# A two-layer Perceiver block: layer norms interleaved over tiles, row maxima from centred rows, one convolution tap on another engine

### What does this kernel compute?

```
def _layernorm(x, axis=-1, eps=1e-05):
    m = jnp.mean(x, axis=axis, keepdims=True)
    v = jnp.var(x, axis=axis, keepdims=True)
    return (x - m) / jnp.sqrt(v + eps)

x = x + _L0_xattn_ref(_layernorm(x), ctx_1024, mask, ...)   # attention over 8192 rows
x = x + _L0_attn_ref(_layernorm(x), ...)                    # retention scan, gate
x = x + _L0_ffn_ref(_layernorm(x), ...)                     # gated FFN on quantised values
x = x + _L1_xattn_ref(_layernorm(x), ctx_1024, ...)         # best row of 8192, then attention
x = x + _L1_attn_ref(_layernorm(x), ...)                    # Mamba-2: projection, convolution, scan
x = x + _L1_ffn_ref(_layernorm(x), ...)                     # FFN with quantised rows and a convolution
```

```
out = b[None, None, :]
for k in range(K):                                  # K = 4
    out = out + xp[:, k:k + L, :] * w[:, k][None, None, :]
xBC = jax.nn.silu(out)
```

### Which lines change?

In `add_and_norm`, which takes the place of the loops at the end of s1, s2 and s3, VectorE adds a tile and takes its statistics, and only then scales the tile before it. In s5's `quantise_row_tile` the row is centred, its largest magnitude is taken from the centred row, and the reciprocal of the deviation is multiplied into the scale afterwards. The convolution's first tap goes from VectorE to GpSimd. The fills and the order of the turns are not touched.

```diff
@@ -211,6 +212,24 @@
             dve.wait_ge(ln_steps, 2 * n)
             return dve.tensor_scalar(XN[:, t, :], X[:, t, :], MV[:, t, 0:1], RSTD[:, t:t + 1],
                                      ALU.subtract, ALU.mult)
+
+        STATS_STEP = (1, 2, 4, 6)
+        ROOT_STEP = (3, 5, 7, 8)
+
+        def add_and_norm(dve, stage, finished, scale=None):
+
+            for t in range(NT + 1):
+                if t < NT:
+                    add_tile(dve, stage, t, scale=scale)
+                    dve.bn_stats(STATS[:, t, :], X[:, t, :]).then_inc(ln_steps, 1)
+                    dve.wait_ge(ln_steps, 2 * NT * (stage + 1) + STATS_STEP[t])
+                    dve.bn_aggr(MV[:, t, :], STATS[:, t, :]).then_inc(ln_var, 1)
+                if t:
+                    dve.wait_ge(ln_std, NT * (stage + 1) + t)
+                    dve.reciprocal(RSTD[:, t - 1:t], STD[:, t - 1:t]).then_inc(ln_steps, 1)
+                    dve.wait_ge(ln_steps, 2 * NT * (stage + 1) + ROOT_STEP[t - 1])
+                    finished(t - 1, dve.tensor_scalar(XN[:, t - 1, :], X[:, t - 1, :], MV[:, t - 1, 0:1],
+                                                      RSTD[:, t - 1:t], ALU.subtract, ALU.mult))
 
         def norm_act(act, stage):
             for t in range(NT):
@@ -926,11 +945,14 @@
                                               op0=ALU.mult, op1=ALU.mult))
                 dve.scalar_tensor_tensor(out=Y[:, e, :], in0=Y[:, e, :], scalar=LNB[:, e:e + 1], in1=GATE[:, e, :],
                                          op0=ALU.add, op1=ALU.mult).then_inc(s1_mod, 1)
-            for t in range(NT):
-                add_tile(dve, 1, t)
-                link(norm_tile(dve, 2, t))
+
+            def row_magnitude(t, ins):
+
+                link(ins)
                 dve.tensor_reduce(TILE_MAG[:, 0, t:t + 1], XN[:, t, :], AX.X, ALU.max,
                                   apply_absolute_value=True).then_inc(s2_tmag, 1)
+
+            add_and_norm(dve, 1, row_magnitude)
 
         def s1_pe(pe):
             pe.wait_ge(s1_w_lo, 5)
@@ -1260,9 +1282,7 @@
                 dve.wait_ge(s2_sg_r, SLICES + g + 1)
                 dve.scalar_tensor_tensor(out=HID_LO[:, g, :], in0=GT[:, g, :], scalar=ROUND, in1=HID_HI[:, g, :],
                                          op0=ALU.subtract, op1=ALU.subtract).then_inc(s2_hid, 1)
-            for t in range(NT):
-                add_tile(dve, 2, t, scale=HUNIT)
-                norm_tile(dve, 3, t).then_inc(ln_xn, 1)
+            add_and_norm(dve, 2, lambda t, ins: ins.then_inc(ln_xn, 1), scale=HUNIT)
 
         def s2_pe(pe):
             fill(pe, 0, 28)
@@ -1681,9 +1701,7 @@
             for g in range(GROUPS - 1):
                 weighted(g)
             weighted_last(GROUPS - 1)
-            for t in range(NT):
-                add_tile(dve, 3, t, scale=1.0 / W_UP)
-                norm_tile(dve, 4, t).then_inc(ln_xn, 1)
+            add_and_norm(dve, 3, lambda t, ins: ins.then_inc(ln_xn, 1), scale=1.0 / W_UP)
 
         def s3_pe(pe):
             pe.wait_ge(w_in[3], 64)
@@ -1958,6 +1976,11 @@
                     link(ins)
                 else:
                     ins.then_inc(pool_marks, 1)
+            pool.wait_ge(small_in, 8 * 16)
+            for g in range(CVT):
+                pool.wait_ge(s4_conv_in, g + 1)
+                pool.tensor_scalar(CV[:, g, :], XBC[:, g, 0:N], CONVW[:, g, 0:1], CONVB[:, g:g + 1],
+                                   ALU.mult, ALU.add).then_inc(pool_marks, 1)
             pool.wait_ge(act_marks, ACT_MARK["s4_ela"])
             for q in range(NT):
                 if q < NT - 1:
@@ -2081,8 +2104,7 @@
             dve.wait_ge(pool_marks, POOL_MARK["s4_pad"])
             for g in range(CVT):
                 dve.wait_ge(s4_conv_in, g + 1)
-                link(dve.tensor_scalar(CV[:, g, :], XBC[:, g, 0:N], CONVW[:, g, 0:1], CONVB[:, g:g + 1],
-                                       ALU.mult, ALU.add))
+                dve.wait_ge(pool_marks, POOL_MARK[f"s4_tap{g}"])
                 for k in range(1, 4):
                     ins = dve.scalar_tensor_tensor(out=CV[:, g, :], in0=XBC[:, g, k:k + N], scalar=CONVW[:, g, k:k + 1],
                                                    in1=CV[:, g, :], op0=ALU.mult, op1=ALU.add)
@@ -2340,11 +2362,20 @@
 
         def quantise_row_tile(dve, link, t):
 
-            link(norm_tile(dve, 5, t))
-            link(dve.tensor_reduce(XCL[:, t:t + 1], XN[:, t, :], AX.X, ALU.max, apply_absolute_value=True))
-            link(dve.tensor_scalar(XCL[:, t:t + 1], XCL[:, t:t + 1], 1e-5, None, ALU.max))
+            n = NT * 5 + t + 1
+            dve.bn_stats(STATS[:, t, :], X[:, t, :]).then_inc(ln_steps, 1)
+            dve.wait_ge(ln_steps, 2 * n - 1)
+            dve.bn_aggr(MV[:, t, :], STATS[:, t, :]).then_inc(ln_var, 1)
+            dve.wait_ge(ln_var, n)
+            link(dve.tensor_scalar(XN[:, t, :], X[:, t, :], MV[:, t, 0:1], None, ALU.subtract))
+            link.note(dve.tensor_reduce(XCL[:, t:t + 1], XN[:, t, :], AX.X, ALU.max, apply_absolute_value=True))
+            dve.wait_ge(ln_std, n)
+            dve.reciprocal(RSTD[:, t:t + 1], STD[:, t:t + 1]).then_inc(ln_steps, 1)
+            dve.wait_ge(ln_steps, 2 * n)
+            link.wait()
+            link(dve.tensor_scalar(XCL[:, t:t + 1], XCL[:, t:t + 1], RSTD[:, t:t + 1], 1e-5, ALU.mult, ALU.max))
             link(dve.reciprocal(XSC[:, t:t + 1], XCL[:, t:t + 1]))
-            link(dve.tensor_scalar(XSC[:, t:t + 1], XSC[:, t:t + 1], 127.0, None, ALU.mult))
+            link(dve.tensor_scalar(XSC[:, t:t + 1], XSC[:, t:t + 1], 127.0, RSTD[:, t:t + 1], ALU.mult, ALU.mult))
             link(dve.tensor_scalar(XN[:, t, :], XN[:, t, :], XSC[:, t:t + 1], ROUND, ALU.mult, ALU.add))
             link(dve.tensor_scalar(XUNIT[:, t:t + 1], XCL[:, t:t + 1], 1.0 / 127.0, None, ALU.mult))
             dve.tensor_scalar(XN[:, t, :], XN[:, t, :], ROUND, XUNIT[:, t:t + 1], ALU.subtract, ALU.mult).then_inc(ln_xn, 1)
```

More of the change, by code:

```diff
@@ L169, in marks @@
             return {name: n + 1 for n, name in enumerate(names)}
+        TAPS = [f"s4_tap{g}" for g in range(CVT)]
         PE_MARK = marks("s0_turned", "s0_spread", "s0_close", "s0_den", "s1_mean", "s1_var", "s1_spread", "s3_sums0", "s3_sums1", "s3_sums2", "s3_sums3", "s4_dt_psum", "s4_sums", "s5_scale_psum")
@@ L174, in perceiver_kernel @@
         ACT_MARK = marks("s1_std", "s3_mks_hi", "s3_wc_up", "s3_wc_hi", "s4_softplus", "s4_ela", "s4_std_early", "s4_std_last")
-        POOL_MARK = marks("s0_primed", "const_ready", "s1_wall", "s3_primed", "s3_iota", "s3_ones", "s3_wc", "s4_pad", "s4_select", "s4_wout")
+        POOL_MARK = marks("s0_primed", "const_ready", "s1_wall", "s3_primed", "s3_iota", "s3_ones", "s3_wc", "s4_pad", "s4_select", *TAPS, "s4_wout")
         pe_marks = sem("pe_marks")
```

### What does the profiler show before the change?

The page is one execution under the profiler, slowest core; times in us unless marked ns, Lnnn a source line. Parts: engine busy times, 40 slices in busy tenths (PEclk is TensorE's granted clock), DMA queues, the critical chain, the costliest instruction groups (busy, mean ns, idle before and its releaser), DMA issues.

```text
span 1104.6 us, 14650 instructions
## 1 busy us (share of the span) xinstructions
PE 1025.6 (93%) x4907; PEld 481.3 (44%) x4907; DVE 821.7 (74%) x1186; ACT 495.0 (45%) x739; POOL 405.3 (37%) x218
## 2 busy tenths in 40 slices
PE   7999999999999989999839999999988889888997
PEld 3444444444444444544314444444452234465453
DVE  5566666799999558585974479999957777476897
ACT  2255555566666627415774211101036725356164
POOL 4287787400000363100002086776426740084003
PEclk9999999999999999999959999999999999999999
DMA  6146454623434056402010235435310020000001
GB/s 233 66 154 192 157 183 161 218 95 111 170 142 144 17 211 247 173 3 94 1 44 33 98 136 211 177 154 210 80 39 1 1 79 1 1 2 1 2 1 39
DMA packets 41831, 112.65 MB, mean 102 GB/s; under 512 B 4512, under 2 KB 15296, under 8 KB 35648
## 3 DMA queue, kind: packets, MB, share of 16 engines
q1 hardware_dynamic: 38592, 101.13, 26.1%
q10 hardware_dynamic: 2880, 9.96, 2.7%
q0 software_dynamic: 320, 1.05, 0.3%
HBM read 103.18 MB, written 7.34 MB: 100 GB/s over the span
## 4 chain that ended last, share of the span: by engine, by line
PE 69%; DVE 18%; ACT 5%; issue 3%; DMA 3%; POOL 1%; DVEq 0%; SPq 0%; ACTq 0%; POOLq 0%
PE PS L767 5%; PE PS L768 5%; PE PS L769 5%; PE PS L798 5%; PE PS L800 5%; PE PS L799 5%; PE PS L1709 5%; PE PS L1711 5%; PE PS L1710 5%; PE PS L249 3%; PE PS L251 3%; PE PS L250 3%; DVE arena L2087 2%; DMA arena<-in_w 2%; DVE arena L1632 2%
## 5 line engine op out<-in xcount | busy, mean ns | idle before, releaser
L798 PE MATMUL PS<-arena 128*128 128x512 f16 x256 | 97.0, 379 | 2.4 <-DVE arena L689 1.3
L767 PE MATMUL PS<-arena 128*128 128x512 f16 x256 | 97.0, 379 | 2.0 <-DVE arena L616 2.0
L1709 PE MATMUL PS<-arena 128*128 128x512 f16 x256 | 97.0, 379 | 1.8 <-DVE arena L1555 1.8
L768 PE MATMUL PS<-arena 128*128 128x512 f16 x256 | 97.0, 379 | 0.0
L769 PE MATMUL PS<-arena 128*128 128x512 f16 x256 | 97.0, 379 | 0.0
L1710 PE MATMUL PS<-arena 128*128 128x512 f16 x256 | 97.0, 379 | 0.0
L1711 PE MATMUL PS<-arena 128*128 128x512 f16 x256 | 97.0, 379 | 0.0
L800 PE MATMUL PS<-arena 128*128 128x512 f16 x256 | 97.0, 379 | 0.0
L799 PE MATMUL PS<-arena 128*128 128x512 f16 x256 | 97.0, 379 | 0.0
L623 DVE TENSOR_TENSOR arena<-PS,arena 128x512 f32<-128x512 f32 x64 | 43.6, 681 | 58.0 <-ACT arena L547 58.0
L481 POOL TENSOR_TENSOR arena<-arena 128x2048 f16<-128x2048 f32 x16 | 66.0, 4127 | 38.4 <-ACT arena L540 38.1
(11 more groups left out here) (381 smaller groups left out, 2437.1 us busy)
## 6 DMA issues: line engine op xcount, KB each, us to landing
arena<-in_ctxT SPq DMA_DIRECT2D x32, 1024.0 KB, 6.2
arena<-in_ctx SPq DMA_DIRECT2D x16, 1024.0 KB, 5.3
arena<-in_w ACTq DMA_DIRECT2D x8, 1024.0 KB, 5.4
arena<-in_w SPq DMA_DIRECT2D x8, 1024.0 KB, 6.6
XN<-in_ffnGU SPq DMA_DIRECT2D x16, 384.0 KB, 3.4
XN<-in_WinT SPq DMA_DIRECT2D x16, 290.0 KB, 5.0
gu_hi<-arena SPq DMA_DIRECT2D x16, 192.0 KB, 3.5
gu_lo<-arena SPq DMA_DIRECT2D x16, 192.0 KB, 3.4
```

Of the source, the lines that this page charges most:

```text
L767: pe.matmul(bank, CHI[:, b, e, cols], QHI[:, e, :], start=(e == 0), stop=False)
L768: pe.matmul(bank, CHI[:, b, e, cols], QLO[:, e, :], start=False, stop=False)
L798: pe.matmul(PS[:, t, :], PHI[:, j, cols], CHI[:, b, j, :], start=False, stop=False)
L1709: pe.matmul(bank, QHI3[:, e, cols], CHI3[:, b, e, :], start=(e == 0), stop=False)
```

### How fast was the old version?

| what | value |
|---|---|
| median of 3 runs | 1110.4 us (1108.04 to 1111.61) |
| profiled execution, its own time | 1106.35 us |
| span in the profile | 1104.6 us |
| TensorE (PE) busy | 1025.6 us, 93% |
| VectorE (DVE) busy | 821.7 us, 74% |
| ScalarE (ACT) busy | 495.0 us, 45% |
| GpSimd (POOL) busy | 405.3 us, 37% |
| chain that ended last | PE 69%, DVE 18%, ACT 5%, issue 3%, DMA 3%, POOL 1% |

### What was predicted before the run?

TensorE was taken to set the pace wherever it has matmuls, waiting for VectorE where the change acts. Terms of -2.7, +2.0, +0.5, -0.6 and -1.0 summed to -1.8 us, giving 1108.6 us, range 1105.8 to 1111.6.

### Did it help?

New time over old: 0.9958, so close to no change.

The changed kernel took 1105.05 us (median of 5, 1104.84 to 1106.19) against 1110.4 us (median of 5, 1108.04 to 1112.61) for the kernel before: ratio 0.9958, 95% interval 0.9943 to 0.9973. By the ratio that is 4.7 us, 3.0 to 6.3 (the medians themselves lie 5.35 us apart). The predicted 1108.6 us had the direction, but the time lies under the range. The two traces differ by far less, 1.5 us of span, and the mean granted clock of the trace after is the lower one, 0.983 against 0.988.

What follows compares the result with a forecast made beforehand.

Steps and rivals of the forecast that it cites:

- The convolution, forecast at -2.7 us: End of the convolution: GpSimd's tap hides within TensorE's 2.59 us per tile; gain at most TensorE's wait, about 2.7 us.
- the danger that the prediction named: Convolution: GpSimd and VectorE hold each other up, gain lost and one microsecond more, about 1112 us; chance of slower 0.12.
- The last stage, forecast at -1.0 us: Last stage: row maximum covers the wait in four tiles, 1.4 us, 1.0 counted because eighteen fills then bind.
- Before the gated FFN: Norm there: no fill hangs on tile 2, arriving projections take part of four 0.36 us waits; gain of 0.6 us.
- Before the second cross-attention: Norm there: eight fills hang on tile 2, which comes later; loss of about 0.5 us.
- Before the Mamba projection: Norm there: tile 2 scaled behind tile 3's statistics, ten fills and tile 3's turn hang on it; loss of 2.0 us.

### Why was the prediction wrong in size?

**The main cause.** The kernel became 4.7 us faster (3.0 to 6.3), and the largest piece is the convolution: with one of its four taps moved from VectorE to GpSimd and nothing else, the kernel took 1106.63 us against 1110.16, ratio 0.9973, 3.0 us (1.1 to 4.9). TensorE's stop behind the convolution went from 2.68 to 0.33 us, and the stage gained 2.4 us in the changed kernel. Besides, the stop had a second price. In three of four traces of kernels with the taps on VectorE and the stop left open, the granted clock fell from 2.4 to 1.2 GHz for part of the stretch behind it, 1.5 to 1.7 us lost on the matmuls there. With the stop closed it did not fall in any of three traces. With the stop merely filled with matmuls whose result nobody reads, the taps still on VectorE, the clock stayed at 1.00 in 948 to 956 us where an execution alike up to that place showed 0.87 and 0.70; that kernel took 1109.06 us, ratio 0.9974 (0.9953 to 0.9996). The Trainium skill, "TensorE: Matmul & The Clock Gate", section "What's actually happening", says that a block gates TensorE's clock by how busy the engine has recently been; the pair with the stop open and filled agrees.

**The step that failed: the stop was priced at its length, from one execution.** The prediction capped the convolution's gain at TensorE's wait, about 2.7 us, put the clock behind that wait at nothing, added what each stage would move in the one trace, -1.8 us, and set that against the median of 1110.4 us. The five stretches together moved -2.9 us: the step was short by 1 us in its other terms, told below, and by the 1.5 to 1.7 us of the clock. The profiled execution of the kernel before was one of the shortest, 1104.6 us of span at a mean clock of 0.988; of 35 others only six lay within 1 us of it, the longest at 1114.1 us and 0.979. It has the stop but no fall of the clock behind it, so the trace could not show that price.

-2.9 us and another 1.5 to 1.7 us make 4.4 to 4.6 us, near the measured 4.7, but this is a fit and not a proof. That the clock falls behind the stop in most executions is inferred from three traces of four. The lists of executions give one mean clock each, not the place of the falls, and they do not show the difference: the median of the mean clocks is 0.983 both for 35 executions of the kernel before and for twelve with the tap moved alone. Other falls also differ between executions: at the end of the second cross-attention in five of eight traces, about 1.7 us each, with and without the tap moved; in the last stage in every trace but that of before, 0.9 to 2.2 us. Some of the gain may be such falls that happened to be fewer on one side; how many there are in an average execution stays open. The three parts, each measured alone (3.0 us gained by the tap, 1.6 by the row maxima, 1.1 lost by the norms), make 3.4 us together, with wide intervals.

**The convolution, forecast at -2.7 us.** Right about the stop and nearly right in its length: -2.4 us in the changed kernel, -2.24 us with the tap moved alone. GpSimd and VectorE did hold each other up, the danger that the prediction named. VectorE's middle tap grew from 0.75 to 1.15 us, so of the 0.54 us saved per tile 0.40 went back. It was not enough to lose the gain, since the period of a tile still fell from 2.82 to about 2.6 us, as fast as TensorE delivers.

**The last stage, forecast at -1.0 us: under-sized.** Taking the row maximum from the centred row covers ScalarE's square root in every tile, a tile takes 4.79 instead of 5.18 us, and 1.5 us arrived. The eighteen fill matmuls between the last two turns did bind, as forecast, but 0.5 us later than assumed. With this change alone the kernel took 1108.72 us, ratio 0.9986 (0.9968 to 1.0004).

**The norms.** Their loops were changed so that a tile is scaled only behind the next tile's statistics. Before the gated FFN a gain of 0.6 us was forecast, and 0.6 us came. Before the second cross-attention a loss of 0.5 us was forecast, for the fills that hang on tile 2; it was a gain of 0.35 us. The term was mis-sized because a tile takes 2.23 us and not 2.72: with a neighbour's aggregation in front of it the reciprocal starts 0.10 us after the start of that aggregation, so more than the wait of 0.36 us falls away. Before the Mamba projection the forecast loss of 2.0 us came in size (+2.0), partly for another reason, so the agreement is in part luck. Against the start of the stage, tile 2's scaling began 1.55 us later, because it did wait for tile 3's statistics, and the ten fills and tile 3's turn waited for it. The rest is GpSimd: its preparation of the next stage starts when tile 3 has been added, and now falls on the scaling, which took 1.18 us instead of 0.55. With the old loop put back in this place alone, the scalings took 0.55 and 0.70 us instead of 1.18 and 2.06, tile 2 was turned at 903.71 instead of 905.34 us, and the kernel took 1104.65 us, ratio 0.9940 against 0.9958, intervals that overlap. The three norms alone took 1111.36 us, ratio 1.0010 (0.9995 to 1.0025): they do not explain the gain.

### What carries over to other kernels?

Where the runs of a kernel spread more than a change is worth, look whether the profiled execution is a typical one: compare its time and its mean granted clock with those of the others before adding terms to a median. A stop of TensorE is to be priced with the clock of the matmuls behind it, and a run with the stop filled separates the two. When a loop is interleaved, look which later tile the fixed fills hang on, and what another engine starts at the same signal.

### What did the runs show of the hardware?

- A stop of TensorE of 2.68 to 2.70 us was enough for the granted clock to fall behind it in three traces and not in a fourth; two of the four are executions of the same code. The fall cost 1.5 to 1.7 us on the matmuls behind it.
- VectorE and GpSimd slowed each other in the convolution, where both read SBUF: VectorE's `scalar_tensor_tensor` on two SBUF tiles took 1.15 instead of 0.75 us, GpSimd's `tensor_scalar` up to 1.33 instead of 0.69. The start and end times suggest that one waited for the other for part of the time: GpSimd's tap at 940.45 ended at 941.78, 0.65 us after VectorE's first tap had, and VectorE's middle tap ended 0.53 us after that. The Trainium skill, "SBUF — State Buffer", section "Who interferes with whom", says that a VectorE instruction with two SBUF inputs contends with a GpSimd instruction that reads SBUF; the trace agrees.
- VectorE's `tensor_scalar` on one SBUF tile took 2.06 us beside GpSimd's `affine_select` and 1.18 us where it began beside its `memset`, against 0.55 us with GpSimd idle; where it met the last 0.4 us of the `memset`, it took 0.70 us.
